# Router projection with the gate matrix stationary and the high and low token columns moving together

### What does this kernel compute?

```
xattn = long convolution of products of ctx (512 channels in heads of 8, length 1024),
        times layernorm(x)
x     = x + tanh(g0) * xattn
n2    = layernorm(x)                         # 4096 tokens of 1024
scores = softmax(n2 @ G)                     # G: 1024 x 8, the router
top 2 of 8 experts per token, gated MLP (128 wide) plus a LoRA (rank 16) per expert
x     = x + tanh(g1) * sum over the chosen experts
```

### What does the change do?

The two operands of the projection are exchanged. The gate chunk (16 columns: hi and lo) is the stationary operand, and the token chunk moves, its high and low halves side by side (256 columns). One matmul per chunk instead of two, eight instead of sixteen per tile. The result now lies with the 16 gate columns on partitions and the tokens along the row: `XP[0:16, 0:256]`. It has to be turned back:

- ScalarE's `take_small` copies 16 x 256 instead of 128 x 8, into `gated`, a 128 x 256 tile that VectorE clears once at the start.
- TensorE has a new step `turn`: two transposes of 128 x 128 of `gated` into the second bank of `XP`. In a body it stands behind `shared(i,1)`, ahead of `conv(i,1,0)`.
- VectorE's `take_lr` is a reduce over four groups of eight columns (hi x hi, lo gate, lo tokens, and the product of both lows, which was left out before) instead of an add, waits for `turn`, and stands behind `total(i,0,3)` instead of ahead of it.

`n2_hi` and `n2_lo` become one tile `n2_parts`, with the halves of a chunk next to each other.

```diff
-        n2_hi, n2_lo = sb("n2_hi", [P, NC, P], F32R), sb("n2_lo", [P, NC, P], F32R)
+        n2_parts = sb("n2_parts", [P, NC, 2, P], F32R)
-        p_small = sb("p_small", [P, E])
+        gated = sb("gated", [P, 2 * P])
...
                 def take_small(i):
                     eng.wait_ge(ag_ready, i + 1)
-                    if not (isinstance(i, int) and i < 1):
-                        eng.wait_ge(lr_done, i)
-                    nc.scalar.copy(p_small[:], XP[:, E:2 * E]).then_inc(small_done, 1)
+                    if isinstance(i, int) and i < 1:
+                        eng.wait_ge(gated_zero, 1)
+                    else:
+                        eng.wait_ge(turned, i)
+                    nc.scalar.copy(gated[0:2 * E, :], XP[0:2 * E, 0:2 * P]).then_inc(small_done, 1)
...
                 def take_lr(i):
-                    eng.wait_ge(ag_ready, i + 1)
+                    eng.wait_ge(turned, i + 1)
                     at = slice(i, i + 1) if isinstance(i, int) else bass.ds(i, 1)
                     to = logits[:, at, :].rearrange("p o n -> p (o n)")
-                    eng.wait_ge(small_done, i + 1)
-                    nc.vector.tensor_tensor(to, XP[:, 0:E], p_small[:], ALU.add).then_inc(lr_done, 1)
-
-
+                    nc.vector.tensor_reduce(to, view(XP[:], [[1, E], [P, 2], [E, 2]], HALF), AX.XY, ALU.add).then_inc(lr_done, 1)
...
                     multiply(i, p, 0, 3)
+                    total(i, p, 0, 3)
                     if not (isinstance(i, int) and i < 2):
                         take_lr(i - 2)
-                    total(i, p, 0, 3)
...
                     for c in range(NC):
-                        nc.tensor.matmul(XP[:, 0:2 * E], n2_hi[:, c, :], ag_parts[:, c].rearrange("p o n -> p (o n)"),
-                                         start=c == 0, stop=False)
-                        mm = nc.tensor.matmul(XP[:, 0:E], n2_lo[:, c, :], ag_parts[:, c, 0, :], start=False, stop=c == NC - 1)
+                        mm = nc.tensor.matmul(XP[0:2 * E, 0:2 * P], ag_parts[:, c].rearrange("p o n -> p (o n)"),
+                                              n2_parts[:, c].rearrange("p o n -> p (o n)"), start=c == 0, stop=c == NC - 1)
                     mm.then_inc(ag_ready, 1)
+
+                def turn(i):
+                    eng.wait_ge(small_done, i + 1)
+                    for half in range(2):
+                        mm = nc.tensor.transpose(XP[:, HALF + half * P:HALF + (half + 1) * P],
+                                                 gated[:, half * P:(half + 1) * P], ident[:])
+                    mm.then_inc(turned, 1)
...
                     shared(i, 1)
+                    if not (isinstance(i, int) and i < 2):
+                        turn(i - 2)
                     conv(i, 1, 0)
...
                 project(NT - 2)
+                turn(NT - 2)
                 transpose_n2(NT - 1, 1)
                 project(NT - 1)
+                turn(NT - 1)
```

More of the change, by code:

```diff
@@ L179, in attend @@
         lr_done = sem("lr_done")
+        turned = sem("turned")
+        gated_zero = sem("gated_zero")
         w_in, whi_done, wlo_done, w_out = sem("w_in"), sem("whi_done"), sem("wlo_done"), sem("w_out")
@@ L442, in high_n2 @@
                         eng.wait_ge(ag_ready, i)
-                    nc.scalar.copy(n2_hi[:], XP[:].rearrange("p (c n) -> p c n", c=NC)).then_inc(n2hi_done, 1)
+                    nc.scalar.copy(n2_parts[:, :, 0, :], XP[:].rearrange("p (c n) -> p c n", c=NC)).then_inc(n2hi_done, 1)
                 def take_small(i):
                     eng.wait_ge(ag_ready, i + 1)
-                    if not (isinstance(i, int) and i < 1):
-                        eng.wait_ge(lr_done, i)
-                    nc.scalar.copy(p_small[:], XP[:, E:2 * E]).then_inc(small_done, 1)
+                    if isinstance(i, int) and i < 1:
[3 more added lines that the diff above has]
+                    nc.scalar.copy(gated[0:2 * E, :], XP[0:2 * E, 0:2 * P]).then_inc(small_done, 1)
                 eng.wait_ge(k_sum, 1)
@@ L555, in low_n2 @@
                     eng.wait_ge(n2hi_done, i + 1)
-                    nc.vector.tensor_tensor(n2_lo[:], XP[:].rearrange("p (c n) -> p c n", c=NC), n2_hi[:].bitcast(F32),
+                    nc.vector.tensor_tensor(n2_parts[:, :, 1, :], XP[:].rearrange("p (c n) -> p c n", c=NC), n2_parts[:, :, 0, :].bitcast(F32),
                                             ALU.subtract).then_inc(n2lo_done, 1)
                 def take_lr(i):
-                    eng.wait_ge(ag_ready, i + 1)
+                    eng.wait_ge(turned, i + 1)
                     at = slice(i, i + 1) if isinstance(i, int) else bass.ds(i, 1)
                     to = logits[:, at, :].rearrange("p o n -> p (o n)")
-                    eng.wait_ge(small_done, i + 1)
-                    nc.vector.tensor_tensor(to, XP[:, 0:E], p_small[:], ALU.add).then_inc(lr_done, 1)
+                    nc.vector.tensor_reduce(to, view(XP[:], [[1, E], [P, 2], [E, 2]], HALF), AX.XY, ALU.add).then_inc(lr_done, 1)
+                nc.vector.memset(gated[:], 0.0).then_inc(gated_zero, 1)
                 nc.vector.memset(epsc[:], EPS)
```

### What did one profiled run look like?

One profiled execution on the slowest core, in us unless ns is written; L12 is line 12 of the kernel. 1 busy time (PEld: TensorE's weight loads), 2 busy tenths in 40 slices (PEclk: granted clock), 3 DMA queues, 4 the chain that ended last, 5 costly groups with the idle time before them and its releaser, 6 DMA issues. The chain is left out here.

```text
span 1527.8 us, 34088 instructions
## 1 busy us (share of the span) xinstructions
PE 1417.1 (93%) x10482; PEld 1380.8 (90%) x10483; DVE 1151.5 (75%) x1923; ACT 774.4 (51%) x1359; POOL 1113.6 (73%) x982
## 2 busy tenths in 40 slices
PE   3999999999999999999999999933699999999994
PEld 3999999999999999999999999933699999999994
DVE  2999999999999999999999999948245454444542
ACT  5555665666566665656565666310233343433331
POOL 6998988898898989898989898405155555555552
PEclk9999999999999999999999999955799999999998
DMA  6666676767676767676767676345389999999984
GB/s 198 196 220 221 208 222 208 226 203 234 202 221 205 238 196 228 200 232 202 227 200 226 208 219 214 131 158 125 88 180 271 239 238 239 259 263 219 245 172 79
DMA packets 114343, 315.46 MB, mean 206 GB/s; under 512 B 25152, under 2 KB 25664, under 8 KB 114304
## 3 DMA queue, kind: packets, MB, share of 16 engines
q1 hardware_dynamic: 93728, 239.96, 50.2%
q0 software_dynamic: 20576, 75.04, 22.1%
HBM read 215.66 MB, written 100.86 MB: 207 GB/s over the span
## 5 line engine op out<-in xcount | busy, mean ns | idle before, releaser
L532 DVE TENSOR_REDUCE oT<-z 128x128 f32<-128x1280 f32 x256 | 380.4, 1486 | 7.8
L633 PE MATMUL Y<-kvhi,t_hi 128*128 128x288 f32 x1280 | 383.1, 299 | 0.0
L634 PE MATMUL Y<-kvlo,t_hi 128*128 128x288 f32 x1280 | 378.4, 296 | 0.0
L635 PE MATMUL Y<-kvhi,t_lo 128*128 128x288 f32 x1280 | 377.6, 295 | 0.0
L307 POOL TENSOR_TENSOR kvlo<-kv,kvhi 128x1152 fp32r<-128x1152 f32 x128 | 340.6, 2684 | 0.0
L290 POOL TENSOR_TENSOR kv<-cT 128x768 f32<-128x768 f32 x128 | 238.0, 1859 | 9.3 <-DMA cT<-in_c 9.3
L635 PEld LDWEIGHTS Y<-kvhi,t_lo 128*128 128x128 f32 x1280 | 241.4, 189 | 0.0
L634 PEld LDWEIGHTS Y<-kvlo,t_hi 128*128 128x128 f32 x1280 | 241.3, 189 | 0.0
L633 PEld LDWEIGHTS Y<-kvhi,t_hi 128*128 128x128 f32 x1280 | 241.1, 188 | 0.0
L515 DVE TENSOR_TENSOR z<-Y,qT 128x512 f32<-128x512 f32 x256 | 176.9, 691 | 51.2 <-PE Y L635 42.4
L1230 PE MATMUL GU<-wt_hi,xu_hi 128*128 x568 | 171.5, 302 | 0.0
(11 more groups left out here) (172 smaller groups left out, 3402.8 us busy)
## 6 DMA issues: line engine op xcount, KB each, us to landing
cT<-in_c SPq DMA_DIRECT2D x32, 768.0 KB, 8.0
t_hi<-khi SPq DMA_DIRECT2D x64, 384.0 KB, 3.6
t_lo<-klo SPq DMA_DIRECT2D x64, 384.0 KB, 5.0
u_hi<-kshi SPq DMA_DIRECT2D x64, 320.0 KB, 5.8
u_lo<-kslo SPq DMA_DIRECT2D x64, 320.0 KB, 6.9
x_nat<-in_x SPq DMA_DIRECT2D x32, 512.0 KB, 4.1
out<-x_new SPq DMA_DIRECT2D x32, 512.0 KB, 4.8
normed<-n SPq DMA_DIRECT2D x32, 512.0 KB, 7.5
```

The source lines that it names most:

```text
L532: nc.vector.tensor_reduce(oT[p][:, 2 * r:2 * r + 2, h * IB:(h + 1) * IB], view(z[s][:], [[ZC, 2], [2, IB], [2 * IB, ZS], [1, 2]]), AX.XY, ...
L633: nc.tensor.matmul(out, w_hi[:, w], m_hi[:, c, :], start=start, stop=False)
L634: nc.tensor.matmul(out, w_hi[:, w], m_lo[:, c, :], start=False, stop=False)
L635: return nc.tensor.matmul(out, w_lo[:, w], m_hi[:, c, :], start=False, stop=stop)
```

### What were the times without the change?

| | |
|---|---|
| median of three runs | 1526.3 us |
| the profiled execution's own time | 1529.94 us |
| its span, first to last instruction | 1527.8 us |
| TensorE matmul busy | 1417.1 us, 93% |
| VectorE busy | 1151.5 us, 75% |
| GpSimd busy | 1113.6 us, 73% |
| ScalarE busy | 774.4 us, 51% |
| mean granted TensorE clock | 0.964 |

### What was expected?

TensorE's stream was taken to bound each body, VectorE just keeping up. 30 bodies x 0.43 = 12.9 us plus 1.6 us in the tail gave 14.5 us less, 1526.3 to 1511.8 us; range 1505.5 to 1519.5 us.

### What happened to the run time?

Change in run time: -1.1%.

| | before | changed |
|---|---|---|
| median | 1526.11 us (4 runs) | 1510.28 us (4 runs, 1509.64 to 1511.30) |
| ratio to before, 95% interval | | 0.9894 [0.9877, 0.9911] |
| profiled execution, own time | 1529.94 us | 1509.93 us |
| its span | 1527.8 us | 1508.1 us |
| start to start of a body | 30.28 us | 29.84 us |

A forecast was written before the change was run, and what follows sets the result against it.

The forecast's parts named there:

- TensorE sets the period, VectorE just keeps up: Bodies of `attend`: a TensorE stream repeating every 30.28 us, with VectorE waiting for TensorE 1.8 us a body.
- The projection from 1.79 to 0.96 us: Projection in each body: sixteen matmuls at 0.112 us replaced by eight at 0.12 us.
- The line through 288 and 512 columns: Matmul price from pitches of 0.133 and 0.229 us: 0.43 ns a column plus 0.010 us, 0.119 us for 256.
- The turn 0.22 us, its copy hidden: Between projection and `transpose_n2`: two transposes cost 0.22 us; ScalarE's 371 ns copy causes TensorE no wait.
- The wait at `transpose_n2`: TensorE waits there for the later `take_lr`, losing 0.13 + 0.05 of 0.61 us; 0.43 us a body is left.
- VectorE's wait ahead of `multiply(i,1,0)` under 0.2 us: In each body, VectorE's wait of 0.84 us there shrinks by 0.61 and 0.18 to about 0.05 us.
- The rival "no wait": At `transpose_n2`: no wait comes, the full 0.61 us a body stays, 1506.4 us; chance 10%.
- The rival "the narrow operand changes the array": Projection: the 16-column stationary operand makes running matmuls finish at step in and out, 0.33 us a body; chance 10%.
- in both forms: Narrow-operand rival: mild, drain at the edges only, 1517 us; or the eight also cannot overlap among themselves, 1556 us.
- The rival "given back": Bodies: a second VectorE wait replaces the first, leaving only the tail's gain, 1525 us; chance 7%.
- The tail: Last two projections, at the 1.2 GHz clock: gains of 1.3 + 0.3 = 1.6 us.
- The bodies: The 30 bodies with a projection at full clock: 30 x 0.43 = 12.9 us gained.

The follow-up runs named there:

- turn twice: Changed kernel with `take_lr` moved ahead of `total(i,0,3)` and the two transposes of `turn` done twice; 1512.04 us.
- no low matmuls: Kernel before the change, without its eight matmuls of the low token parts (line 711); 1494.52 us, ratio 0.9793.
- early kernel: Changed kernel with `take_lr` moved back ahead of `total(i,0,3)`; 1505.47 us, ratio 0.9856; timed again 1507.05 us.
- the spare reduces: Changed kernel with two more reduces ahead of the one in `take_lr`, into tiles nobody reads; 1516.53 us.
- the wide form: Changed kernel with `take_lr` ahead of `total(i,0,3)` and the gate chunk padded with zeros to 128 stationary columns; 1505.61 us.

### Why was the prediction right, step by step?

- **TensorE sets the period, VectorE just keeps up.** Shown: 0.22 us more on TensorE gave 0.22 more (turn twice), 0.90 less gave 0.90 less (no low matmuls).
- **The projection from 1.79 to 0.96 us.** Measured 0.94. The line through 288 and 512 columns held at 256 columns within 2%. The formula of the Trainium skill ("TensorE: Matmul & The Clock Gate", "Back-to-back issue gap"), which the page gives for an isolated matmul and not for a stream, would be 0.87; the trace gives 0.117 us a matmul, where it has 0.109.
- **The turn 0.22 us, its copy hidden.** Measured 0.22, and 344 ns for the copy (371 forecast); no wait. So TensorE's own work shrank by 1.79 - 0.94 - 0.22 = 0.63 us where 0.61 was forecast. The copy's start is set by ScalarE's own work, no longer by the projection.
- **The wait at `transpose_n2`.** Forecast 0.13 + 0.05; measured 0.17 + 0.03. The reduce took 0.18 us as estimated. The sum of the parts, 29.85 us, came out at 29.84. What TensorE saved beyond the forecast, 0.02 us, went into this wait, which ends when VectorE is done. The early kernel shows that it is this wait and nothing else; the spare reduces that it follows `take_lr`.
- **VectorE's wait ahead of `multiply(i,1,0)` under 0.2 us.** Forecast about 0.05, measured 0.11: the reduce delays VectorE's next instruction by 0.10 us and not by its record of 0.18, and 0.84 - 0.63 - 0.10 = 0.11. VectorE starts that multiply just where it starts in the early kernel (6.93 and 6.94 us after the projection's start, medians), because in both it waits for the same last matmul of TensorE.
- **The rival "no wait"** would have needed 29.67 us; that is what the kernel with `take_lr` early has (29.65).
- **The rival "the narrow operand changes the array"** fell, in both forms. The profile of the changed kernel marks the matmul `128*16`, no gap stands at its edges, and the wide form is no shorter. The rule of the Trainium skill ("TensorEngine Tiling (Array Packing)", "Key Properties") that a change of the tiling mode drains TensorE shows no cost here; the trace agrees with what "PSUM — Partial Sum Buffer", "The four PSUM rules", says of float32r, that its matmuls force the full column group, as far as time can tell.
- **The rival "given back"** fell with the period.
- **The tail was mis-sized**, 1.6 us forecast against 1.4 + 0.8 = 2.2. The first part was 1.3 and came to 1.4; the second was 0.3 and came to 0.8. At the low clock I took twice the full-clock price, 0.24 us a matmul. In the trace the eight start 0.213 us apart there, just as the sixteen of before do. From the start of the last group to ScalarE's copy are 1.92 us now and 3.61 before: 1.7 less, not 1.5. The turn took less too. From the copy's start to the end of the last write of `logits` are 1.33 us now and 0.43 before, 0.90 more, where 0.2 for the copy and 1.0 for the rest were forecast: 0.42 from the copy's start to the first transpose, 0.72 more to the start of the reduce.

```profile
993.68 1.89 PE L713 MATMUL XP<-n_parts,ag_parts 128*16 128x256 f32 x8 [2.36 <-DVE n_parts L560]
996.02 0.69 PE L720 MATMUL XP<-const_ident,gated 128*128 128x128 f32 x2 [0.45 <-ACT gated L453]
```

ScalarE between the two:

```profile
995.60 0.36 ACT L453 COPY gated<-XP 16x256 f32<-16x256 f32 x1 [3.23 <-PE XP L713]
```

The bodies gave 12.7 + 0.45 = 13.2 us (12.9 forecast), the tail 2.2 (1.6), together 15.3 in the traces; the medians differ by 15.8 with an interval of about 13.5 to 19 us. The forecast of 14.5 us lies 0.8 below the traces, 0.6 of it from the tail.

### What carries over to other kernels?

Where a matmul moves few columns, its price is that of its stationary operand (0.112 us for 128 columns here, whether 8 or 16 moved); exchange the operands when the other side is narrow, and count the transposes that turn the result back. When a stream gets shorter, look at every buffer it shares: a reader that was two microseconds early can become the last to let go, and one place earlier in the order of its engine was worth another 4 to 5 us, a quarter to a third of the change's own gain. Read the distance from start to start on TensorE: the wait of 0.17 us was printed nowhere here, and one of 0.36 us as 0.19. Compare two close versions by the stretch that the edit touches: the rest of this kernel scatters by more than they differ.

### What did the runs show of the hardware that was not expected?

- A matmul with 16 stationary columns (fp32r) and 128 moving ones follows its predecessor after 0.060 us at the full clock, with 256 after 0.117 us.
- At the low clock (0.50 granted at the end of `attend`) the eight with 256 moving columns start 0.213 us apart, and the sixteen of before, with 128 stationary columns and 8 or 16 moving ones, 0.213 us too.
- With 256 moving columns, 128 stationary ones cost 0.96 us for eight up to the next start, 16 stationary ones 0.93: nearly the same, whereas sixteen matmuls with 16 or 8 moving columns on 128 stationary ones took 1.79 us.
- Three small reduces in a row on VectorE start 0.10 us apart, with records of 0.18 us each.
- Two transposes between two runs of wide matmuls cost 0.22 us, of which 0.09 falls on the matmul after the next start.
